# Folding the B and C channels' convolution tile onto both partition halves

## The chip, the core and the metric

The kernel runs on one core of one Trainium2 chip. The metric is the time of one execution on the device in microseconds. The engines are TensorE (PE, with its weight loads PEld), VectorE (DVE), ScalarE (ACT), GpSimd (POOL) and SyncE (SP). A profile of one execution is read beside the times.

## What is computed

Sixteen images of 192 channels and 32 x 32 pixels pass through a convolutional state-space layer, then attention, then a mixture of four experts. The part that matters here is the first layer, cut to its core:

```python
zxbcdt = useq @ in_proj_w.T                       # 192 -> 384 (z) + 448 (xBC) + 12 (dt)
xBC = depthwise_3x3(xBC) + conv_b                 # 448 = 384 (x) + 32 (B) + 32 (C) channels
xBC = silu(xBC)
y = chunk_scan(x, dt, A, B, C) + D * x            # 8 chunks of 128 tokens
out = (layernorm(y) * norm_w + norm_b) * z @ out_proj_w.T
```

Each of the 448 channels is convolved on its own with a 3 x 3 kernel, zeros around the picture.

## The kernel before

One loop runs over the images. Channels lie on the 128 partitions and the 1024 pixels of an image along them, so the 448 convolved channels make `CONV_TILES` = 4 tiles: three full ones for x (`G` = 3) and a fourth with B on partitions 0 to 31 and C on 32 to 63. The other 64 partitions of the fourth tile hold nothing that is used, and their taps have zero weights.

TensorE projects each tile in two halves of 512 pixels, `("proj", m, 0)` and `("proj", m, 1)`, into a ring of three PSUM banks. ScalarE copies each half into `x_pad[:, m % 2]`, a picture with one border row above and below and a pitch of 33 (`projected`, `out_of`, line 899). GpSimd writes the borders' zeros once an image (lines 814 to 816). VectorE then runs nine taps over the tile, all of 1024 elements: the first multiplies the window by a per-channel weight (line 616), the other eight multiply and add to `xs[:, m]` (line 618). Each tap waits for the one before. ScalarE applies silu with the bias in place (line 932). The order on VectorE is tile 0, one expert's outputs (`add_outputs`, lines 481 and 489), tile 1, `time_steps(1)`, tile 2, `time_steps(2)`, tile 3, `time_steps(3)`, one more `add_outputs`. On ScalarE it is: silu of tile 0 and 1, the copies of tile 3 and of the six halves of z, a logarithm for the time steps (line 957), silu of tile 2, silu of tile 3.

After the last silu TensorE starts the chunk scan, a loop over 8 chunks of 128 tokens. It transposes x (line 1098), sums the decays (lines 1159 and 1162), copies C four times and transposes B into bank `c4` (lines 1164 and 1165), which VectorE copies to `c_b` (line 636), multiplies C by B (line 1189) and builds the decay matrices from `ramp` (line 1193). TensorE also runs the experts of the image before in between (lines 1047 to 1077): two groups of six units of them during the first three convolution tiles. Every engine has its own instruction stream; semaphores count each fill and each read of a PSUM bank.

Of the kernel before, what the change touches and what calls it, by code (L numbers as in the profile page):

```python
# [7 lines left out]
P = 128  # L8
# [3 lines left out]
ACT = mybir.ActivationFunctionType  # L12
# [5 lines left out]
IMG = 32  # L18
TOK = IMG * IMG
CH = TOK // P  # L20
HALVES = 2
HTOK = TOK // HALVES
CPH = CH // HALVES
REST = C_MODEL - P
D_INNER = 2 * C_MODEL
D_STATE = 32
HEADDIM = 32
NH = D_INNER // HEADDIM
G = D_INNER // P
# [9 lines left out]
PAD = IMG + 2  # L39
PITCH = IMG + 1  # L40
# [6 lines left out]
CONV_TILES = G + 1  # L47
# [105 lines left out]
def hybrid_block(nc, images, ins, out):  # L153
    ctx = ExitStack()
    with ctx:
        def sb(name, shape, dt=F32, scope=ctx):
            return scope.enter_context(nc.sbuf_tensor(name, shape, dt))
# [17 lines left out]
        conv_w = sb("conv_w", [P, CONV_TILES, 9])  # L175
        conv_b = sb("conv_b", [P, CONV_TILES])
# [8 lines left out]
        ident = sb("ident", [P, P])  # L185
        upper = sb("upper", [P, P])
        strict = sb("strict", [P, P])
        c_copies = sb("c_copies", [2 * D_STATE, P])
        earlier = sb("earlier", [P, EXPERTS, EXPERTS])
        gather_o = sb("gather_o", [P, AD + 1])  # L190
        ident_h = sb("ident_h", [P, P], BF16)
# [4 lines left out]
        acc = sb("acc", [P, 2, TOK])  # L196
# [17 lines left out]
        c_b = [x1[:, 7, 0:P + D_STATE], x1[:, 4, 0:P + D_STATE]]  # L214
# [11 lines left out]
        xs = sb("xs", [P, CONV_TILES, TOK], F32, ssm)  # L226
# [6 lines left out]
        x_pad = sb("x_pad", [P, 2, PAD * PITCH + 2], F32, part)  # L233
# [45 lines left out]
        def bank(name):  # L279

            b = FILLS[name][1]
            return front_ps[:, b] if b < 4 else h_ps[:, b - 4]
# [15 lines left out]
        S = {name: ctx.enter_context(nc.semaphore(name)) for name in PER}  # L298
# [8 lines left out]
        def at(it, name, n):  # L307


            return it * PER[name] + (FIRST.get(name, 0) + n)  # L310
# [5 lines left out]
        def full(it, name):  # L316

            return at(it, "filled", FILLS[name][0] + 1)

        def reader(name):  # L320

            return S["drained_" + FILLS[name][2]]

        def read(it, name):

            return at(it, "drained_" + FILLS[name][2], RANK[name] + 1)
# [16 lines left out]
        def window(m, row, col, rows=IMG):  # L343

            at = row * PITCH + col
            return x_pad[:, m % 2, at:at + rows * PITCH].rearrange("p (a b) -> p a b", b=PITCH)[:, :, 0:IMG]

        def tok(c):
            return slice(c * P, (c + 1) * P)

        def half(n):
            return slice(n * HTOK, (n + 1) * HTOK)


        staged = [(w_in, 0, W_ALL, ins["w_in"]), (w_qkv, 0, 3 * C_MODEL, ins["w_qkv"]),
# [75 lines left out]
        def _(dve):  # L431
# [16 lines left out]
            for k, (t, c0, n, src) in enumerate(staged):  # L448
                dve.wait_ge(raw_in[k % 2], 16 * (k // 2 + 1))
                if t is w_2:  # L450
                    raw = w_raw[:, k % 2, 0, 0:n].rearrange("p (a b) -> p a b", a=HT)
                    w = w_2[:, c0 * HT:(c0 + 1) * HT, :]
                    a, b = raw[:, :, 0:P], raw[:, :, P:C_MODEL]
# [54 lines left out]
            def front(it, experts):  # L508
# [51 lines left out]
                ps = bank(("gn_mean",))  # L560
# [47 lines left out]
                dve.wait_ge(S["pad_zero"], at(it, "pad_zero", 1))  # L608
                for m in range(CONV_TILES):
                    dve.wait_ge(reader(("proj", m, 1)), read(it, ("proj", m, 1)))  # L610
                    acc = xs[:, m, :].rearrange("p (a b) -> p a b", a=IMG)
                    for t in range(9):
                        win = window(m, t // 3, t % 3)
                        w = conv_w[:, m, t:t + 1]
                        if t == 0:
                            last = v.tensor_scalar(acc, win, w, None, ALU.mult)
                        else:
                            last = v.scalar_tensor_tensor(acc, win, w, acc, ALU.mult, ALU.add)  # L618
                        if t < 8:
                            link(last)  # L620
                    last.then_inc(S["conv_done"], 1)
                    if experts and m == 0:
                        add_outputs(it, 0)
                    if m > 0:
                        time_steps(m)
# [7 lines left out]
                for c in range(CH + 1):  # L633
# [3 lines left out]
                    if c > 0:  # L637
                        dve.wait_ge(S["filled"], full(it, ("y", c - 1)))
                        ps = bank(("y", c - 1))
# [11 lines left out]
                    if c < CH:  # L651
# [15 lines left out]
                        for g in range(G):  # L667
                            dve.wait_ge(reader(("d", c, g)), read(it, ("d", c, g)))
                            a = att[:, g * HPG:(g + 1) * HPG, :]
# [100 lines left out]
                other = pr.unsqueeze(2).to_broadcast([P, CH, EXPERTS, EXPERTS])  # L770
# [103 lines left out]
        def _(act):  # L874
            s = nc.scalar
# [20 lines left out]
            def front(it, experts):  # L896
# [25 lines left out]
                def projected(m):  # L922
                    for n in range(HALVES):
                        ps = bank(("proj", m, n))
                        if m < CONV_TILES:
                            out_of(("proj", m, n), window(m, 1 + n * IMG // 2, 1, IMG // 2), ps.rearrange("p (a b) -> p a b", b=IMG))
                        else:
                            out_of(("proj", m, n), z_t[:, m - CONV_TILES, half(n)], ps)

                def silu(m):  # L930
                    act.wait_ge(S["conv_done"], at(it, "conv_done", m + 1))
                    s.activation(xs[:, m, :], xs[:, m, :], ACT.Silu, bias=conv_b[:, m:m + 1]).then_inc(S["silu_done"], 1)  # L932

                if experts:
                    for u in range(4, HT):
# [103 lines left out]
        def _(pe):  # L1039
            mm = nc.tensor.matmul  # L1040
# [53 lines left out]
            def front(it, experts):  # L1094
# [55 lines left out]
                for c in range(CH + 1):  # L1150
                    if c < CH:
                        ps = bank(("xt", c))
                        transposed(("xt", c), [(ps[:, g * P:(g + 1) * P], xs[:, g, tok(c)], P) for g in range(G)])

                        pe.wait_ge(reader(before(("decay", c))), freed(it, ("decay", c)))
                        pe.wait_ge(S["rep_ready"], at(it, "rep_ready", c + 1))
                        ps = bank(("decay", c))
                        for g in range(G):
                            mm(ps[:, g * P:(g + 1) * P],
                               da_rep[:, g * P:(g + 1) * P],  # L1160
                               upper[:], start=True, stop=True)
                        mm(ps[:, D_INNER:D_INNER + NH], strict[:], da_t[:, c, :], start=True, stop=True).then_inc(S["filled"], 1)
                        pe.wait_ge(reader(before(("c4", c))), freed(it, ("c4", c)))
                        mm(bank(("c4", c))[:, 0:P], c_copies[:], xs[0:2 * D_STATE, G, tok(c)], start=True, stop=True)
                        nc.tensor.transpose(bank(("c4", c))[:, P:P + D_STATE], xs[0:D_STATE, G, tok(c)],
                                            ident[0:D_STATE, 0:D_STATE]).then_inc(S["filled"], 1)
                    if c > 0:
                        b = c - 1
                        ps = bank(("y", b))
                        pe.wait_ge(reader(before(("y", b))), freed(it, ("y", b)))  # L1170
                        pe.wait_ge(S["sbd_ready"], at(it, "sbd_ready", 1 + b * HPG))
                        for g in range(G):
                            pe.wait_ge(S["att_ready"], at(it, "att_ready", b * G + g + 1))
                            mm(ps[:, g * P:(g + 1) * P], state_bd[:, g, :], c_dec[:, g, :], start=True, stop=False, skip_group_check=True)  # L1174
                            for r in range(HPG):
                                h = g * HPG + r
                                last = mm(ps[r * HEADDIM:(r + 1) * HEADDIM, g * P:(g + 1) * P], x_dt[:, h, :], att[:, h, :],  # L1177
                                          start=False, stop=True, skip_group_check=True)
                        if c < CH:
                            for r in range(HPG):  # L1180
                                last = mm(ps[r * D_STATE:(r + 1) * D_STATE, D_INNER:D_INNER + G * HEADDIM], c_b[b % 2][:, P:P + D_STATE],
                                          x_w[:].rearrange("p (g r) q -> p g r q", g=G)[:, :, r, :], start=True, stop=True,
                                          skip_group_check=True)
                        last.then_inc(S["filled"], 1)
                    if c < CH:
                        if c > 0:
                            pe.wait_ge(S["att_ready"], at(it, "att_ready", c * G))
                        pe.wait_ge(reader(("c4", c)), read(it, ("c4", c)))
                        mm(bank(("cb", c))[:, 0:P], xs[0:D_STATE, G, tok(c)], c_b[c % 2][0:D_STATE, 0:P], start=True, stop=True).then_inc(S["filled"], 1)
                        pe.wait_ge(S["ramp_ready"], at(it, "ramp_ready", c + 1))  # L1190
                        for g in range(G):
                            pe.wait_ge(reader(before(("d", c, g))), freed(it, ("d", c, g)))
                            mm(bank(("d", c, g)), strict[:], ramp[:, g * HPG:(g + 1) * HPG, :], start=True, stop=True).then_inc(S["filled"], 1)  # L1193
# [11 lines left out]
                for c in range(CH):  # L1205
                    if c % CPH == 0:
                        pe.wait_ge(S["gated"], at(it, "gated", (c // CPH + 1) * G))
                    ps = bank(("x1", c))
# [114 lines left out]
                for c in range(CH):  # L1323
                    pe.wait_ge(reader(("split2", c // CPH, 1)), read(it, ("split2", c // CPH, 1)))
                    ps = bank(("t2", c))[:, 0:C_MODEL]
# [3 lines left out]
                for n in range(HALVES):  # L1329
                    pe.wait_ge(reader(("t2", n * CPH + CPH - 1)), read(it, ("t2", n * CPH + CPH - 1)))  # L1330
                    for b in range(2):
                        ps = bank(("t2t", n, b))
# [87 lines left out]
```

## Time and profile before

| what | value |
|---|---|
| median of 3 runs | 7308.36 us (7301.77 to 7309.77) |
| profiled execution | 7306.24 us |
| its span, first to last instruction | 7304.3 us |
| mean granted TensorE clock | 0.874 |
| busy: PE, DVE, ACT, POOL | 87%, 55%, 46%, 21% |
| VectorE's taps (lines 616 and 618) | 48.0 + 736.2 us |
| ScalarE's silu (line 932) | 73.6 us |

The span is that of the profiled execution; the 1.9 us around it are start and end. A busy share is a mean over stages of different kinds, so it does not say which engine sets the end of a stage. A granted clock of 1.00 is 2.4 GHz and 0.50 is 1.2 GHz.

### The profile page before, as it was taken

The numbers are of one execution on the slowest core, as the hardware profiler recorded it, in microseconds if no ns is written. First come the engines' busy times: TensorE is split into PE (matmuls) and PEld (weight loads), VectorE is DVE, ScalarE is ACT, GpSimd is POOL, SyncE is SP. The second block draws the span as 40 slices with busy tenths as digits, with TensorE's granted clock in tenths as the row PEclk, the third lists the DMA queues.
The fourth block names the chain that finished last, engine by engine and source line by source line (L and its number), as shares of the span: only waits on it lengthen the run. The fifth ranks groups of instructions, "written<-read, shape, count | busy, mean of one in ns | idle before, by whom it ended". The sixth has DMA issues, their size and how long they took to land.

```text
span 7304.3 us, 107767 instructions
## 1 busy us (share of the span) xinstructions
PE 6346.2 (87%) x34224; PEld 4380.5 (60%) x34224; DVE 4033.2 (55%) x8392; ACT 3342.9 (46%) x5542; POOL 1516.5 (21%) x1572
## 2 busy tenths in 40 slices
PE   4778989889898898988989898898988989889898
PEld 3455656656566565666656566565665656666566
DVE  6555465554745546465464655546555465554642
ACT  2334535445353444635435454353544535444364
POOL 1012122121222112221212211212212122221223
PEclk8778889798897988979889898888979889798898
DMA  1000000000000000000000000000000000000000
GB/s 51 5 8 5 12 7 3 11 8 11 5 3 11 7 11 5 5 8 7 11 5 11 7 3 11 5 11 7 3 10 8 11 5 3 11 7 11 5 5 6
DMA packets 24094, 62.01 MB, mean 8 GB/s; under 512 B 5074, under 2 KB 5908, under 8 KB 23444
## 3 DMA queue, kind: packets, MB, share of 16 engines
q1 hardware_dynamic: 23444, 53.99, 2.5%
q8 instruction: 329, 5.39, 0.3%
q14 instruction: 321, 2.63, 0.1%
HBM read 41.39 MB, written 12.58 MB: 7 GB/s over the span
## 4 chain that ended last, share of the span: by engine, by line
PE 69%; DVE 18%; issue 6%; ACT 6%; DMA 0%; POOL 0%; DVEq 0%; SPq 0%; ACTq 0%; POOLq 0%
PE h_ps L1047 11%; PE front_ps L1047 9%; DVE xs L618 8%; PE front_ps L1098 6%; PE front_ps L1271 6%; PE front_ps L1193 5%; PE front_ps L1255 5%; PE h_ps L1242 3%; PE front_ps L1284 3%; PE front_ps L1174 2%; PE front_ps L1211 2%; PE front_ps L1177 2%; DVE mx L713 2%; PE y_ps L1076 2%; PE y_ps L1073 1%
## 5 line engine op out<-in xcount | busy, mean ns | idle before, releaser
L806 POOL TENSOR_TENSOR h_lo<-h_raw,h_hi 128x512 fp32r<-128x512 f32 x768 | 1064.4, 1394 | 3978.4 <-ACT h_hi L889 3975.8
L1047 PE MATMUL h_ps<-ffn_in,w 128*128 128x512 f32 x3840 | 1085.9, 422 | 85.0 <-DVE mx L713 48.3
L1047 PEld LDWEIGHTS h_ps<-ffn_in,w 128*128 128x128 f32 x3840 | 762.4, 203 | 299.9 <-DVE mx L713 71.3
L888 ACT ACTIVATE h_raw<-h_ps,b 128x512 f32<-128x512 f32 x768 | 529.1, 689 | 677.5 <-PE y_ps L1077 485.8
L713 DVE TENSOR_REDUCE mx<-h_ps 128x1 f32<-128x512 f32 (+3 forms) x1152 | 589.8, 553 | 354.4 <-PE h_ps L1242 284.9
L618 DVE SCALAR_TENSOR_TENSOR xs<-x_pad,conv_w,xs 128x1024 f32<-128x1024 f32 x512 | 736.2, 1438 | 18.3
L899 ACT ACTIVATE probs<-front_ps 128x512 f32<-128x512 f32 (+3 forms) x1152 | 505.5, 489 | 508.4 <-PE front_ps L1258 359.7
L481 DVE SCALAR_TENSOR_TENSOR y_ps<-y_ps,b,gate_rows 128x512 f32<-128x512 f32 x256 | 181.4, 754 | 664.1 <-PE y_ps L1077 664.1
L889 ACT ACTIVATE h_hi<-h_ps,b 128x512 fp32r<-128x512 f32 x768 | 526.1, 685 | 0.0
L899 ACT ACTIVATE att<-front_ps 128x512 f32<-128x512 f32 x384 | 229.4, 597 | 632.2 <-PE front_ps L1193 632.2
L1271 PE MATMUL front_ps<-probs,v_tok 128*32 128x512 f32 (+3 forms) x2304 | 494.7, 507 | 0.0
L1271 PE MATMUL front_ps<-probs,ones 128*32 128x512 f32 (+3 forms) x2304 | 494.7, 507 | 0.0
L1255 PEld LDWEIGHTS front_ps<-q_t,k_t 98*128 98x128 f32 x1152 | 215.2, 195 | 438.5 <-ACT probs L899 333.2
L1242 PE MATMUL h_ps<-k_t,q_t 96*128 96x512 f32 (+3 forms) x1152 | 416.4, 425 | 57.3 <-DVE mx L713 28.5
L1255 PE MATMUL front_ps<-q_t,k_t 98*128 98x512 f32 (+3 forms) x1152 | 434.7, 431 | 33.6 <-ACT probs L899 33.6
L1193 PE MATMUL front_ps<-ramp,strict 128*128 128x512 f32 x768 | 433.0, 684 | 0.0
L1098 PE MATMUL front_ps<-ident,xs 128*128 128x128 f32 x768 | 131.4, 297 | 258.5 <-ACT xs L932 231.2
L1047 PE MATMUL front_ps<-x_hat,w_in 128*128 128x512 f32 x1120 | 308.9, 432 | 53.8 <-ACT x_pad L899 31.6
L1076 PE MATMUL y_ps<-h_lo,w 128*128 128x512 f32 x768 | 307.8, 401 | 14.5 <-POOL h_lo L806 14.4
L728 DVE RECIPROCAL o_rec<-front_ps 128x8 f32<-128x8 f32 x96 | 20.0, 208 | 530.5 <-PE front_ps L1284 530.5
L1098 PEld LDWEIGHTS front_ps<-ident,xs 128*128 128x128 f32 x768 | 95.8, 150 | 353.2 <-issue 270.4
L1072 PE MATMUL y_ps<-h_hi,w 128*128 128x512 f32 x768 | 306.6, 399 | 0.0
(221 smaller groups left out, 12126.0 us busy)
## 6 DMA issues: line engine op xcount, KB each, us to landing
x_raw<-x_dram SPq DMA_DIRECT2D x16, 512.0 KB, 3.9
x_raw<-x_dram SPq DMA_DIRECT2D x32, 256.0 KB, 4.8
x_res<-x_dram SPq DMA_DIRECT2D x16, 512.0 KB, 3.8
out_dram<-acc SPq DMA_DIRECT2D x32, 256.0 KB, 2.0
x<-group_mean_dram SPq DMA_DIRECT2D x16, 256.0 KB, 2.8
x_res<-x_dram SPq DMA_DIRECT2D x16, 256.0 KB, 4.5
out_dram<-acc SPq DMA_DIRECT2D x32, 128.0 KB, 2.3
w_raw<-w_dram SPq DMA_DIRECT2D x4, 768.0 KB, 4.9
```

Of the source, the lines that this page charges most:

```text
L618: last = v.scalar_tensor_tensor(acc, win, w, acc, ALU.mult, ALU.add)
L713: v.reduce_max(mx[:, k:k + 1], bank(("max", h, k))[:, 0:n], AXX).then_inc(S["drained_dve"], 1)
L806: p.tensor_tensor(h_lo[:, u % 2, :], h_raw[:, u % 2, :], h_hi[:, u % 2, :].bitcast(F32), ALU.subtract).then_inc(S["h_lo_ready"], 1)
L888: s.activation(h_raw[:, u % 2, :], up_ps(u), ACT.Gelu, bias=b1[:, col:col + 1])
L889: s.activation(h_hi[:, u % 2, :], up_ps(u), ACT.Gelu, bias=b1[:, col:col + 1]).then_inc(S["h_hi_ready"], 1)
L899: s.activation(dst, src, func, **kw).then_inc(S["drained_act"], 1)
L1047: last = mm(dst, l, r, start=start and i == 0, stop=stop and i == 4)
L1098: last = nc.tensor.transpose(dst, src, ident[0:k, 0:k])
L1193: mm(bank(("d", c, g)), strict[:], ramp[:, g * HPG:(g + 1) * HPG, :], start=True, stop=True).then_inc(S["filled"], 1)
L1242: last = mm(ps[:, 0:n], q_t[0:3 * AD, h % 2, tok(t)], k_t[0:3 * AD, h % 2, c0:c0 + n], start=True, stop=not diagonal)
L1255: last = mm(ps[:, 0:n], k_t[0:3 * AD + 2, h % 2, tok(t)], q_t[0:3 * AD + 2, h % 2, c0:c0 + n], start=True, stop=not diagonal)
L1271: last = mm(o[r:r + AD, :], w, probs[:, k % 4, 0:n], start=k < 3, stop=k in (4, 10, 11), skip_group_check=True)
```

## The change

The fourth tile is folded. The upper half of the picture (rows 0 to 15) lies on partitions 0 to 63 and the lower half (rows 16 to 31) on partitions 64 to 127, so that B, C of the upper half and B, C of the lower half fill the 128 partitions, and a tap or silu of this tile works on 512 elements. ScalarE's copy of each projected half goes to its own partition half, as 64 partitions by 512. Each half needs one row of the other at the seam: an extra activation per half copies that row of 32 elements to the other partition half, and one more clears the row below the lower half, because the border that GpSimd wrote lies further down. The weights and biases of the 64 channels are given twice. In the chunk scan chunks 0 to 3 read partitions 0 to 63 of the folded tile and chunks 4 to 7 partitions 64 to 127 (`bc`); the constant `c_copies` grows to 128 rows for this.

```diff
+        def bc(c):
+            return c // CPH * 2 * D_STATE, slice(c % CPH * P, (c % CPH + 1) * P)
...
-                    acc = xs[:, m, :].rearrange("p (a b) -> p a b", a=IMG)
+                    rows = IMG if m < G else IMG // 2
+                    acc = xs[:, m, 0:rows * IMG].rearrange("p (a b) -> p a b", a=rows)
                     for t in range(9):
-                        win = window(m, t // 3, t % 3)
+                        win = window(m, t // 3, t % 3, rows)
...
-                        if m < CONV_TILES:
+                        if m == G:
+                            grid = x_pad[:, m % 2, 0:PAD * PITCH].rearrange("p (a b) -> p a b", b=PITCH)
+                            rows = slice(n * 2 * D_STATE, (n + 1) * 2 * D_STATE)
+                            other = slice((1 - n) * 2 * D_STATE, (2 - n) * 2 * D_STATE)
+                            src = ps[0:2 * D_STATE].rearrange("p (a b) -> p a b", b=IMG)
+                            act.wait_ge(S["filled"], full(it, ("proj", m, n)))
+                            s.activation(grid[rows, 1:1 + IMG // 2, 1:1 + IMG], src, ACT.Copy)
+                            if n == 1:
+                                s.activation(grid[rows, 1 + IMG // 2, :], grid[rows, PAD - 1, :], ACT.Copy)
+                            edge, at_row = (IMG // 2 - 1, 0) if n == 0 else (0, 1 + IMG // 2)
+                            s.activation(grid[other, at_row, 1:1 + IMG], src[:, edge, :], ACT.Copy).then_inc(S["drained_act"], 1)
+                        elif m < CONV_TILES:
...
-                    s.activation(xs[:, m, :], xs[:, m, :], ACT.Silu, bias=conv_b[:, m:m + 1]).then_inc(S["silu_done"], 1)
+                    n = TOK if m < G else HTOK
+                    s.activation(xs[:, m, 0:n], xs[:, m, 0:n], ACT.Silu, bias=conv_b[:, m:m + 1]).then_inc(S["silu_done"], 1)
...
-                        mm(bank(("c4", c))[:, 0:P], c_copies[:], xs[0:2 * D_STATE, G, tok(c)], start=True, stop=True)
-                        nc.tensor.transpose(bank(("c4", c))[:, P:P + D_STATE], xs[0:D_STATE, G, tok(c)],
-                                            ident[0:D_STATE, 0:D_STATE]).then_inc(S["filled"], 1)
+                        r, cols = bc(c)
+                        mm(bank(("c4", c))[:, 0:P], c_copies[r:r + 2 * D_STATE, :], xs[r:r + 2 * D_STATE, G, cols], start=True, stop=True)
+                        nc.tensor.transpose(bank(("c4", c))[:, P:P + D_STATE], xs[r:r + D_STATE, G, cols],
+                                            ident[r:r + D_STATE, r:r + D_STATE]).then_inc(S["filled"], 1)
...
-                        mm(bank(("cb", c))[:, 0:P], xs[0:D_STATE, G, tok(c)], c_b[c % 2][0:D_STATE, 0:P], start=True, stop=True).then_inc(S["filled"], 1)
+                        r, cols = bc(c)
+                        mm(bank(("cb", c))[:, 0:P], xs[r:r + D_STATE, G, cols], c_b[c % 2][r:r + D_STATE, 0:P], start=True, stop=True).then_inc(S["filled"], 1)
...
+    twice = np.concatenate([np.arange(D_INNER + 2 * D_STATE), np.arange(D_INNER, D_INNER + 2 * D_STATE)])
...
-    copies = np.zeros((2 * D_STATE, P))
-    copies[D_STATE + idx % D_STATE, idx] = 1
+    copies = idx[:, None] % (2 * D_STATE) == D_STATE + idx[None, :] % D_STATE
```

## Rows read from the trace of the kernel before

**Rows 1.** Parts 1 and 4 of the page of the whole span.

```profile
PE 6346.2 (87%) x34224; PEld 4380.5 (60%) x34224; DVE 4033.2 (55%) x8392; ACT 3342.9 (46%) x5542; POOL 1516.5 (21%) x1572
...
PE 69%; DVE 18%; issue 6%; ACT 6%; DMA 0%; POOL 0%; DVEq 0%; SPq 0%; ACTq 0%; POOLq 0%
```

**Rows 2.** Waits, whole span: who for whom, us, times, longest.

```profile
PE front_ps L1098 <- ACT xs L932: 231.2, 16, 15.3
...
ACT xs L932 <- DVE xs L618: 135.8, 16, 9.3
```

**Rows 3.** Chain of waits, image 11: start us, length, what.

```profile
5005.00 0.77 DVE xs L616
5005.79 1.30 DVE xs L618
...
5016.36 1.16 ACT xs L932
...
5017.63 0.91 PE front_ps L1098 x3
...
5023.72 5.42 PE front_ps L1193 x6
...
5034.02 3.02 PE front_ps L1193 x6
```

**Rows 4.** Busy time by stretch; us, then each engine, PEclk.

```profile
core 0: us, PE busy (x) PEld busy (x) DVE busy (x) ACT busy (x) POOL busy (x), PEclk, DMA share, GB/s
...
5005.00:5016.40 11.40, 0.00 (x0) 0.00 (x0) 11.11 (x10) 2.36 (x3) 0.00 (x0) 0.53 0.00 1
5002.70:5017.60 14.90, 0.00 (x0) 0.00 (x0) 14.35 (x18) 5.79 (x7) 0.00 (x0) 0.60 0.00 1
2320.10:2335.00 14.90, 1.63 (x7) 0.96 (x6) 14.35 (x18) 6.42 (x8) 0.00 (x0) 0.70 0.00 1
5017.60:5029.10 11.50, 9.88 (x23) 5.66 (x24) 5.45 (x13) 2.90 (x4) 2.88 (x4) 0.50 0.00 1
...
5036.80:5044.40 7.60, 7.60 (x61) 4.60 (x60) 5.21 (x16) 2.26 (x5) 3.39 (x7) 1.00 0.00 0
```

**Rows 5.** Groups of fourth tile, image 11: busy us, mean ns.

```profile
L618 DVE SCALAR_TENSOR_TENSOR xs<-x_pad,conv_w,xs 128x1024 f32<-128x1024 f32 x8 | 10.3, 1285 | 0.3
L932 ACT ACTIVATE xs<-xs,conv_b 128x1024 f32<-128x1024 f32 x2 | 2.3, 1148 | 9.0 <-DVE xs L618 9.0
...
L616 DVE TENSOR_SCALAR xs<-x_pad,conv_w 128x1024 f32<-128x1024 f32 x1 | 0.8, 753 | 0.1
```

**Rows 6.** Other VectorE groups, whole span, same columns.

```profile
L481 DVE SCALAR_TENSOR_TENSOR y_ps<-y_ps,b,gate_rows 128x512 f32<-128x512 f32 x256 | 181.4, 754 | 664.1 <-PE y_ps L1077 664.1
...
L682 DVE TENSOR_TENSOR z_t<-z_t,xs 128x512 f32<-128x512 f32 x96 | 66.1, 692 | 26.6 <-ACT xs L899 26.6
...
L600 DVE SCALAR_TENSOR_TENSOR x<-x 128x96 f32<-128x96 f32 x16 | 4.1, 258 | 0.6
...
L598 DVE TENSOR_SCALAR x<-x 128x96 f32<-128x96 f32 x16 | 3.3, 203 | 0.0
```

**Rows 7.** Other ScalarE groups, whole span, same columns.

```profile
L910 ACT ACTIVATE qkv_in<-front_ps 64x512 fp32r<-64x512 f32 x64 | 38.0, 594 | 16.4 <-PE front_ps L1098 16.4
...
L957 ACT ACTIVATE x<-x 128x96 f32<-128x96 f32 x16 | 4.5, 283 | 0.2
L1027 ACT ACTIVATE x<-x 128x32 f32<-128x32 f32 x16 | 3.7, 230 | 143.3 <-DVE x L765 143.3
```

**Rows 8.** Timeline, images 0 and 11: start us, us, instruction [idle before].

```profile
129.61 1.15 ACT L932 ACTIVATE xs<-xs,conv_b 128x1024 f32<-128x1024 f32 x1 [7.09 <-DVE xs L618]
...
5016.36 1.15 ACT L932 ACTIVATE xs<-xs,conv_b 128x1024 f32<-128x1024 f32 x1 [9.03 <-DVE xs L618]
...
5022.55 0.32 DVE L636 COPY x<-front_ps 128x160 f32<-128x160 f32 x1 [3.13 <-PE front_ps L1165]
```

More of the change, by code:

```diff
@@ L187, in hybrid_block @@
         strict = sb("strict", [P, P])
-        c_copies = sb("c_copies", [2 * D_STATE, P])
+        c_copies = sb("c_copies", [P, P])
         earlier = sb("earlier", [P, EXPERTS, EXPERTS])
@@ L1370 @@
     z_w, xbc_w, dt_w = np.split(w_in, [D_INNER, 2 * D_INNER + 2 * D_STATE], axis=1)
-    conv_fill = CONV_TILES * P - (D_INNER + 2 * D_STATE)
+    twice = np.concatenate([np.arange(D_INNER + 2 * D_STATE), np.arange(D_INNER, D_INNER + 2 * D_STATE)])
     qk = np.stack([a["L1_attn_W" + k].reshape(C_MODEL, AH, AD) for k in "qk"], axis=2).reshape(C_MODEL, 2 * C_MODEL)
@@ L1394 @@
         "b2": np.stack([a["L1_ffn_b2"][:, :P].T, np.concatenate([np.zeros((P - REST, EXPERTS)), a["L1_ffn_b2"][:, P:].T])], axis=1),
-        "conv_w": np.pad(a["L0_conv_conv_w"].reshape(-1, 9), ((0, conv_fill), (0, 0))).reshape(CONV_TILES, P, 9).transpose(1, 0, 2),
-        "conv_b": per_tile(np.pad(a["L0_conv_conv_b"], (0, conv_fill))),
+        "conv_w": a["L0_conv_conv_w"].reshape(-1, 9)[twice].reshape(CONV_TILES, P, 9).transpose(1, 0, 2),
+        "conv_b": per_tile(a["L0_conv_conv_b"][twice]),
         "skip_d": per_tile(np.repeat(a["L0_conv_D"], HEADDIM)),
```

## Prediction

> **What bounds the kernel now.** I began with the page's first and fourth part [rows 1]. TensorE is busy for 87% of the span and carries 69% of the chain that ended last; VectorE carries 18% of that chain, though it is busy for only 55%. So there are stretches in which VectorE, not TensorE, sets the end, and the question is whether the edited tile lies in one. The table of waits answers it [rows 2]: TensorE's transposes (line 1098) wait for ScalarE's silu (line 932) 16 times, once an image, 231.2 us in all, 14.45 us each. Silu in turn waits for the taps (line 618) 16 times, 135.8 us in all. The chain of waits for image 11 (counted from 0) shows the same stretch in order [rows 3]: the fourth convolution tile's first tap begins at 5005.00, its eight others follow at 5005.79, silu takes over at 5016.36 and TensorE's transposes for the first chunk at 5017.63. The windows confirm it [rows 4]: in the 11.4 us of the fourth tile TensorE has no instruction at all, GpSimd has none, and VectorE is busy for 11.11 us. The tile is therefore on the path that sets the end, in full, and each microsecond taken from its taps or from its silu lets TensorE start the chunks one microsecond earlier. The chunks that follow are TensorE's own (7.60 busy of 7.60 us in the chunk shown) and move as a block.
>
> **The taps.** Before, the tile costs one tap of the TENSOR_SCALAR kind (753 ns) and eight of the SCALAR_TENSOR_TENSOR kind (1285 ns), each on 1024 elements [rows 5]; the chain puts 1.30 us and a gap of some 20 ns on each of the eight [rows 3], and I leave the gaps as they are. After, each works on 512 elements. No tap of 512 elements is in the trace, so I bound it. From above: the same operation on 512 elements, with its operands in PSUM, takes 754 ns (line 481). From below: the two-input operation without the scalar, on 512 elements of SBUF, takes 692 ns (line 682). The same operation on 96 elements of SBUF takes 258 ns (line 600); a straight line from there to 1285 ns at 1024 gives 718 ns at 512 [rows 5, 6]. I take 718, since it rests on the same operation and memory. Each of the eight then saves 1.285 - 0.718 = 0.567 us (0.531 to 0.593), together 4.54 us (4.25 to 4.74). The first tap: from 203 ns at 96 elements (line 598) to 753 at 1024, the line gives 450 at 512, a saving of 0.30 us; half of the element-dependent part alone, with the strided rows costing what they cost now, gives about 0.26. I take 0.28. The sum is 4.8 us an image.
>
> The Trainium skill ("VectorE: DVE Perf Modes", section "The TRN2 errata", on SBUF-source operations) speaks against part of this: there is a fixed cost per instruction, so half the elements is not half the time, and it gives (N + 151) / 0.96 ns for a two-input fp32 operation, 691 ns at 512 and 1224 at 1024. The trace agrees at 512 (692) and is 61 ns longer for the tap of 1024 [rows 5, 6]. By the page a tap would save 533 ns and the whole change some 4 us less over the run than I forecast.
>
> **Silu.** It falls from 1148 ns [rows 5] to 512 elements. From 283 ns at 96 elements (line 957, without a bias operand) the line to 1148 gives 671; one 0.05 us longer, since the bias is read too, gives 720. I take 0.70, a saving of 0.45 us (0.43 to 0.48) [rows 5, 7]. Silu starts when the taps end and TensorE waits for it, so this counts in full. Taps and silu together: 5.2 us an image, with bounds 4.9 and 5.5.
>
> **What is added, and its cover.** ScalarE's two copies of the fourth tile's projection shrink from 128 to 64 partitions, still 512 elements: the row for 64 partitions that moves data between partition halves takes 594 ns (line 910), so nothing changes there [rows 7]. Three small activations come on top (two edge rows of 32 elements, one row of zeros of 33). Nearest is 230 ns for 32 elements (line 1027); bounds are zero, if they overlap, and 594 ns, if a small one costs as much as a large one. I take 0.23 each, 0.7 us in all, up to 1.8. They delay the copies of z, the Ln step and the third silu on ScalarE, and, through the three PSUM banks that these copies free, TensorE's last projections. All of that ends early: ScalarE sits idle for 9.03 us before the fourth silu in image 11 and for 7.09 us in image 0 [rows 8]. With the taps 4.8 us shorter, 4.2 and 2.3 us remain, against 0.7. So I cost them at nothing; if that cover were gone, they would cost their excess over it. The wait for the edge row holds the copies of z behind it on ScalarE, and TensorE's projections wait for those, inside the same cover.
>
> After silu, the next work that could be late is VectorE's: the time-step operations and the addition of an expert's outputs stand between the last tap and the copy of line 636. There VectorE is idle for 3.13 us [rows 8]; silu's 0.45 us less leaves 2.7, so it stays hidden. The matmuls that now read partitions 64 to 127 in the upper four chunks keep their shapes; I cost them at nothing, since nothing in the trace separates rows by where they start, and at most a few tenths of a microsecond an image. The larger constant table is read once, before the first image.
>
> **TensorE's clock.** In image 11 the granted clock averages 0.60 while TensorE waits 14.9 us: it fell to 1.2 GHz about 3 us into the wait and stayed there for the whole first chunk, 0.50 over 11.5 us; then it is 1.00 [rows 4]. The six matmuls of line 1193 take 5.42 us there and 3.02 in the next chunk [rows 3]. The shorter wait, 14.9 - 5.2 = 9.7 us, is still far longer than 3 us, so I expect the fall and the slow first chunk to stay. But where the clock changes against the work is not fixed: in the image that ends its wait at 2335 it averages 0.70, a fall some 3 us later [rows 4]. If a rise moves by 3 us in either direction in every image, it is worth 1.5 us of TensorE's time each, 24 us over the run.
>
> **The sum.** The profiled execution took 7306.24 us, 1.9 more than its span and 2.1 less than the median of the three runs. 16 images x 5.2 = 83 us off gives 7223. The bounds of taps and silu make 7218 to 7228; with the clock's 24 us either way, 7194 to 7252.
>
> **The rivals.**
> *The taps do not shorten.* If a tap's length came from something other than its elements, only silu's 0.45 x 16 = 7 us would be left: 7299, within 0.2%. Against it speaks 258 ns at 96 elements beside 1285 at 1024 [rows 5, 6]. 0.04.
> *A cover runs out.* ScalarE reaches the fourth silu late. It decides from 4.2 us of added work; three activations at 594 ns make 1.8. At 2 us each, 1.8 us of the gain is lost an image: 7252. 0.05.
> *The clock holds.* With the shorter wait TensorE keeps 2.4 GHz, and the first chunk's 9.88 busy us halve: another 4.9 us an image, 7145. Against it: the fall comes 3 us into the wait and 9.7 us of waiting remain [rows 4]. The Trainium skill ("TensorE: Matmul & The Clock Gate", section "What's actually happening") has the throttled clock as the default that activity releases; by that rule a wait without any matmul cannot hold it, and the trace agrees. 0.03.
> *The clock rises later, and the kernel is slower.* If the earlier start makes the rise come after the third chunk instead of the first, two chunks of 7.6 us [rows 4] run at half rate: 15.2 - 5.2 = 10 us lost an image, 7466. It decides from 10.4 us of delay, where the half rate eats 5.2 us. Against it: the chunks' matmuls are the same ones, and they brought the clock back within the first chunk. 0.04.
> The forecast keeps 0.84.
>
> **How the numbers follow.** What a measurement of this kernel can tell from no change is about 0.2%, 15 us. Faster by more than that: the forecast, the lost cover and the held clock, 0.84 + 0.05 + 0.03 = 0.92; within it 0.04; slower 0.04. The predicted time is the forecast's, 7223. The range takes 7194 to 7252 and reaches to 7190 and 7260 for a cover lost in part.
>
> **What would show it.** Each step can be seen in the profile of the changed kernel: eight fourth-tile taps near 0.72 us and one near 0.47; silu's fourth instance near 0.70; TensorE's wait for silu down from 14.45 to near 9 us an image; ScalarE's idle time before that silu near 3.5 us; the first chunk still at clock 0.50. The prediction is wrong if TensorE's wait ends on anything but silu, if the first chunk's clock differs, or if half-clock stretches elsewhere in the image grow or shrink by several microseconds.

## The result and the profile after

The folded kernel takes 7197.6 us in the median (7195.6 to 7201.0, four runs) against 7309.1 before: a ratio of 0.985 with an interval of 0.983 to 0.987, so 1.5% faster. That lies inside the range, and 25 us below the predicted 7223. The profiled execution has a span of 7197.5 us, 106.8 less than before.

The page's first and fourth part, to be read beside [rows 1]:

```profile
PE 6318.9 (88%) x34224; PEld 4365.3 (61%) x34224; DVE 3956.4 (55%) x8392; ACT 3349.9 (47%) x5590; POOL 1520.6 (21%) x1572
...
PE 69%; DVE 19%; issue 6%; ACT 5%; DMA 0%; POOL 0%; DVEq 0%; SPq 0%; ACTq 0%; POOLq 0%
```

VectorE lost 77 us of busy time and TensorE 27, although TensorE runs the same 34224 matmuls. The second figure is the first sign that more happened than shorter taps.

The waits that answer to [rows 2] (columns: who, for whom, us, times, longest):

```profile
PE front_ps L1115 <- ACT xs L949: 154.3, 16, 10.2
...
ACT xs L949 <- DVE xs L623: 65.6, 16, 4.6
```

TensorE waits 9.64 us an image for silu, where it waited 14.45. ScalarE still waits 4.1 us for the last tap, so nothing that was added to ScalarE is late.

The groups of the fourth tile in image 11 (busy us, mean ns, idle before), which answer to [rows 5]:

```profile
L623 DVE SCALAR_TENSOR_TENSOR xs<-x_pad,conv_w,xs 128x512 f32<-128x512 f32 x8 | 6.0, 752 | 0.3
...
L949 ACT ACTIVATE xs<-xs,conv_b 128x512 f32<-128x512 f32 x1 | 0.7, 723 | 4.2 <-DVE xs L623 4.2
L621 DVE TENSOR_SCALAR xs<-x_pad,conv_w 128x512 f32<-128x512 f32 x1 | 0.5, 486 | 0.1
```

ScalarE's copies of the folded tile in the same image (timeline: start us, us), where the three small activations take 0.19, 0.23 and 0.19 us:

```profile
4923.26 0.58 ACT L936 ACTIVATE x_pad<-front_ps 64x512 f32<-64x512 f32 x1
4923.84 0.19 ACT L940 ACTIVATE x_pad<-front_ps 64x32 f32<-64x32 f32 x1
4923.94 0.58 ACT L936 ACTIVATE x_pad<-front_ps 64x512 f32<-64x512 f32 x1
4924.53 0.23 ACT L938 ACTIVATE x_pad<-x_pad 64x33 f32<-64x33 f32 x1
4924.77 0.19 ACT L940 ACTIVATE x_pad<-front_ps 64x32 f32<-64x32 f32 x1
```

The chain of waits in image 11 (start us, length, what), beside [rows 3]:

```profile
4932.24 0.50 DVE xs L621
4932.77 0.76 DVE xs L623
...
4939.06 0.73 ACT xs L949
4939.92 0.91 PE front_ps L1115 x3
...
4946.01 4.60 PE front_ps L1212 x6
```

The order is the same. What differs beyond the taps and silu is the last line: the six matmuls of line 1212 (1193 before), which the edit does not touch, take 4.60 us instead of 5.42. Windows of the same stretches as in [rows 4], TensorE's wait and the 11.5 us from silu's end, and one over 13 images, from the first tap of image 2 to that of image 15 (before: the first fence; after: the second; the number ahead of the DMA share is the granted clock):

```profile
938.00:6750.28 5812.28, 5126.62 (x27809) 3547.21 (x27808) 3260.95 (x6773) 2725.96 (x4511) 1234.70 (x1274) 0.88 0.03 8
```

```profile
926.39:6649.98 5723.59, 5102.40 (x27809) 3532.47 (x27808) 3198.88 (x6773) 2731.76 (x4550) 1239.55 (x1274) 0.89 0.03 8
...
4939.90:4951.40 11.50, 9.90 (x31) 6.28 (x32) 5.97 (x15) 3.48 (x5) 3.50 (x5) 0.58 0.00 1
4929.90:4939.90 10.00, 0.25 (x2) 0.00 (x0) 9.45 (x17) 5.41 (x7) 0.00 (x0) 0.63 0.00 1
```

The clock still falls during the wait (0.63), and the first chunk still starts at 1.2 GHz. But its 11.5 us now average 0.58 instead of 0.50: 11.5 x 0.08 / 0.5 = 1.8 us fewer at half rate, worth 0.9 us of work. An image takes 5723.59 / 13 = 440.3 us, before 5812.28 / 13 = 447.1: 6.8 us less, of which the taps and silu account for 5.0.

Where the 6.8 us lie, from the traces: the time between the starts (or ends) of the named instructions (by their lines in the kernel before), mean over images 1 to 14, in us.

| stretch of an image | before | after | difference |
|---|---|---|---|
| first tap of tile 0 to first tap of tile 3 | 43.26 | 43.29 | 0.03 |
| to the end of the fourth silu | 12.50 | 7.54 | -4.96 |
| to the first matmul of line 1193 | 6.14 | 6.15 | 0.01 |
| the six of the first chunk | 5.49 | 4.66 | -0.83 |
| to the last of line 1193 in the eighth chunk | 53.60 | 53.40 | -0.20 |
| to the first output projection (line 1211) | 18.58 | 18.38 | -0.20 |
| output projection | 13.43 | 13.43 | 0.00 |
| to the first head's normalisation (line 728) | 67.77 | 67.32 | -0.45 |
| the other heads | 157.57 | 157.79 | 0.22 |
| to the gates | 44.20 | 43.75 | -0.45 |
| to the next image's first tap | 24.60 | 24.60 | 0.00 |
| an image | 447.14 | 440.32 | -6.82 |

One stretch holds 4.96 us, the part of taps and silu: 79 us over 16 images, where 83 were forecast. The other 1.9 us, some 27 of the 106.8 us, are spread over stretches in which the edit changes nothing but the partitions that some of the chunks' matmuls read.

### The profile page after: what moved, and what is told of

It is laid out like the page before. It is cut to its first block, busy times and chain, and to the rows that moved or that the text cites. A ratio compares the mean times of both kernels' runs of the same rounds, so it can differ in the third digit from the quotient of the medians.

```text
span 7197.5 us, 107815 instructions
## 1 busy us (share of the span) xinstructions
PE 6318.9 (88%) x34224; PEld 4365.3 (61%) x34224; DVE 3956.4 (55%) x8392; ACT 3349.9 (47%) x5590; POOL 1520.6 (21%) x1572
## 4 chain that ended last, share of the span: by engine, by line
PE 69%; DVE 19%; issue 6%; ACT 5%; DMA 0%; POOL 0%; DVEq 0%; SPq 0%; ACTq 0%; POOLq 0%
PE h_ps L1064 11%; PE front_ps L1064 9%; DVE xs L623 9%; PE front_ps L1115 6%; PE front_ps L1290 6%; PE front_ps L1212 5%; PE front_ps L1274 5%; PE h_ps L1261 4%; PE front_ps L1303 3%; PE front_ps L1192 2%; PE front_ps L1230 2%; PE front_ps L1195 2%; DVE mx L718 2%; PE y_ps L1093 1%; PE y_ps L1089 1%
## 5 line engine op out<-in xcount | busy, mean ns | idle before, releaser
L623 DVE SCALAR_TENSOR_TENSOR xs<-x_pad,conv_w,xs 128x1024 f32<-128x1024 f32 (+1 forms) x512 | 671.6, 1312 | 18.3
L1089 PE MATMUL y_ps<-h_hi,w 128*128 128x512 f32 x768 | 307.0, 400 | 0.0
L1090 PE MATMUL y_ps<-h_hi,w 128*128 128x512 f32 x768 | 304.7, 397 | 0.0
L1091 PE MATMUL y_ps<-h_hi,w 128*128 128x512 f32 x768 | 304.1, 396 | 0.0
```

## The experiments

Theory A: the further 1.9 us an image come from TensorE's clock, whose rises and falls do not move with the work one for one, so that an earlier start changes how much of the later work runs at 1.2 GHz. Theory B: they belong to some other part of the fold. All times are medians, beside runs of the kernel before on the same chip (7303 to 7305 us).

**Long taps in the folded layout.**

```diff
-                    rows = IMG if m < G else IMG // 2
+                    rows = IMG
```

> The folded kernel, but the fourth tile's nine taps run over 1024 elements again, the second 512 of which nothing reads; silu stays at 512, and ScalarE's small activations and the split of the chunks over two partition halves stay. Theory A (taps and silu give 4.96 us an image directly, the other 1.9 us an image come from TensorE's clock, which rises earlier against the work): the taps take back 4.5 us an image and the clock's share goes with them; only silu's 0.43 x 16 = 7 us stays, about 7300, with 10 us either way for the clock. Theory B (the other 1.9 us an image come from some other part of the fold, the reads from the upper partitions or ScalarE's new order): 1.9 + 0.43 us an image stay, about 7270.

Measured 7279.9, ratio 0.996 (0.995 to 0.998). The tap went back to its old price, and ScalarE's wait for it rose to 141.5 us (the waits of this kernel):

```profile
PE front_ps L1115 <- ACT xs L949: 230.1, 16, 14.7
ACT xs L949 <- DVE xs L623: 141.5, 16, 9.2
```

The time misses theory A's 7300 by more than its margin and lies nearer to B. The trace does not side with B: images take about 444.3 or 446.8 us, mostly by turns. In the short ones the clock rises some 9 us after silu and the six matmuls take 4.2 us, in the long ones some 12 us and 5.5 us, with the same fold in both. If the fold's other parts cost nothing, as the next run shows, silu's 0.42 us an image (7 us over the run) brought 24 us with the clock's changes. By its time this run does not tell the theories apart.

**Half the picture, without the fold.** The kernel before, with the edit's `rows` and `n` in taps and silu, and the chunks reading the upper half:

```diff
-                        mm(bank(("cb", c))[:, 0:P], xs[0:D_STATE, G, tok(c)], c_b[c % 2][0:D_STATE, 0:P], start=True, stop=True).then_inc(S["filled"], 1)
+                        mm(bank(("cb", c))[:, 0:P], xs[0:D_STATE, G, tok(c % CPH)], c_b[c % 2][0:D_STATE, 0:P], start=True, stop=True).then_inc(S["filled"], 1)
```

> The kernel before, not folded, whose fourth tile does taps and silu on the upper half of the picture alone; the lower half is left out, and the lower four chunks read the B and C of the upper four. No small activation, no read from the upper partitions. Theory A: the same time as the folded kernel, 7198 with 6 us either way, and the clock rises some 10 us after the fourth silu, as in the folded kernel. Theory B: only the direct 4.96 us an image, about 7227.

Measured 7197.4, ratio 0.985 (0.983 to 0.987): the folded kernel's time to 0.2 us, 440.3 us an image, with none of the fold's other parts. Theory B falls here: shorter taps and silu are enough for the whole gain. The run also shows that the small activations and the reads from the upper partitions cost nothing that can be measured.

**Delays on the path.** The folded kernel with its first tap repeated 1, 2, 4 or 10 times; each repetition writes the same values and the next tap waits for it, 0.52 us.

```diff
-                    for t in range(9):
+                    for t in [0] * (2 if m == G else 0) + list(range(9)):
```

> The folded kernel with the fourth tile's first tap done three times instead of once: two more instructions of 512 elements, 2 x 0.52 = 1.04 us an image on the chain ahead of silu. Theory A: the clock's rise does not move with the work one for one, so part of the 1.04 us comes back in the first chunk at 2.4 GHz: 7198 to 7208. Theory B (a straight sum): 7198 + 16.6 = 7214.

> The folded kernel with its first tap done twice: one more instruction of 512 elements, 0.52 us an image on the chain ahead of silu. Two more of them gave 49 us where a straight sum gave 17. Theory A (the clock's changes pull the images' period to a few values, 440.3 and 443.5 us so far, and a small delay is swallowed until the next value is reached): 7198 to 7206. Theory B (time grows evenly, only three times as fast as the delay): half of 49, 7222.

> The folded kernel with four more taps of 512 elements, 2.08 us an image. Theory A: the period stays where two more taps put it, 443.5 to 443.8 us, and the time at 7245 to 7253. Theory B (even growth at 3 us for each us): 7198 + 98 = 7296. A straight sum from the folded kernel: 7231.

> The folded kernel with ten more taps of 512 elements, 5.2 us an image: as much as the fold takes from taps and silu (4.96) and 0.24 more. The fold itself stays whole. Theory A (the 28 us beyond taps and silu are the clock's and come with the time alone): everything is given back, 7302 to 7312, and the clock rises 11.7 to 12.1 us after the fourth silu again. Theory B (they belong to another part of the fold): 7198 + 83 = 7281.

| more taps | added on the path, us an image | straight sum, us | measured, us (lowest to highest) | an image, us |
|---|---|---|---|---|
| 0 | 0 | 7198 | 7197.6 (7195.6 to 7201.0) | 440.3 |
| 1 | 0.52 | 7206 | 7204.2 (7201.0 to 7205.0) | 440.8 |
| 2 | 1.05 | 7214 | 7246.8 (7229.0 to 7249.2) | 443.7 |
| 4 | 2.09 | 7231 | 7250.6 (7247.5 to 7252.2) | 443.7 |
| 10 | 5.23 | 7281 | 7305.0 (7299.6 to 7309.9) | 447.2 |

The medians are on no straight line. The second repeated tap cost 43 us, the third and fourth together 4. One of the four runs with two more taps took 7229.0 us, 16 us or more below the other three, so that step is not equally high in every run. I had expected 7198 to 7208 with two more taps and was wrong: I had thought that the clock would soften the delay, and the time grew by three times as much. It is not that the clock then costs more than in the kernel before: that kernel's 7304 us less 79 for taps and silu and plus 17 for the delay make 7242. With two more taps the clock's gain is gone. One tap does not tell a straight sum from steps; four do: 7250.6 against 7231, and against 7296 for even growth. Ten more taps put back a little more path than the fold takes away (5.23 against 4.96 us), with the fold whole, and give 7305.0, ratio 1.000 (0.999 to 1.001) to the kernel before. So the 27 us come and go with the time at which silu ends, not with the fold.

The window of 11.5 us from silu's end shows the clock's part. With two, then four, then ten more taps (one fence a kernel, columns as in [rows 4]):

```profile
4973.30:4984.80 11.50, 9.89 (x23) 5.67 (x24) 5.87 (x14) 2.90 (x4) 2.87 (x4) 0.50 0.00 1
```

```profile
4977.35:4988.85 11.50, 9.91 (x26) 5.90 (x27) 5.84 (x14) 3.07 (x5) 2.94 (x5) 0.53 0.00 1
```

```profile
5015.50:5027.00 11.50, 9.89 (x26) 5.86 (x27) 5.87 (x14) 3.06 (x5) 2.91 (x5) 0.52 0.00 1
```

All three are below the folded kernel's 0.58, and near the 0.50 of before. With ten more taps the clock rises 11.0 to 11.7 us after silu in the images after the first; I had expected 11.7 to 12.1. It is 9.4 to 10.2 in the folded kernel, and 11.4 to 12.1 in the kernel before.

**The clock kept up.** First, matmuls that nothing reads on TensorE while it waits for silu:

```diff
+                pe.wait_ge(reader(before(("decay", 0))), freed(it, ("decay", 0)))
+                for _ in range(36 if experts else 28):
+                    mm(bank(("decay", 0)), w_qkv[:, 0, 0:P], w_qkv[:, 0, 0:512], start=True, stop=True)
                 pe.wait_ge(S["silu_done"], at(it, "silu_done", CONV_TILES))
```

> The folded kernel with matmuls that nothing reads on TensorE while it waits for the fourth silu (36 an image, 28 in the first, 128 x 128 by 512 columns on constant weights, into the bank of the next decay). Theory A: if the granted clock stays at 2.4 GHz into the first chunk, the six matmuls of line 1212 there go from 4.66 us to 3.02 and the work ahead of them from about 3.9 us of busy time at half rate to half of it: 2.5 to 3.5 us an image, 7142 to 7158, unless later stretches give some of it back. Theory B, in which the half clock of the first chunk is not on the path: 7198, no change.

Measured 7195.4, no gain. TensorE's timeline shows why (start us, us, instructions):

```profile
4919.76 8.45 PE L1168 MATMUL front_ps<-w_qkv 128*128 128x512 f32 x36 [0.69 <-ACT z_t L904]
4928.86 0.55 PE L1115 MATMUL front_ps<-ident,xs 128*128 128x128 f32 x3 [0.65 <-ACT xs L949]
4930.57 0.91 PE L1179 MATMUL front_ps<-upper,x 128*128 128x128 f32 x6 [1.17 <-POOL x L830]
...
4933.40 5.49 PE L1215 MATMUL front_ps<-ramp,strict 128*128 128x512 f32 x6
```

The transposes and the decays ran at 2.4 GHz (0.55 and 0.91 us instead of 0.90 and 1.62), but in that light work the clock fell, and the six matmuls took 5.49 us. From silu to the first of them 1.41 us were won; 0.53 us of it went in the six, and the rest in later stretches, to the same 440.3 us an image (mean from image 2 on). Image 1 is the exception: there the clock held, the six took 2.94 us, and the image took 436.7 us.

Then the same in the light work too: 40 in the wait, and, on a free bank, 6 after the first chunk's transposes and 3 ahead of its product of C and B.

```diff
+                def idle_work(n):
+                    for _ in range(n):
+                        mm(bank(("d", 0, 1)), w_qkv[:, 0, 0:P], w_qkv[:, 0, 0:512], start=True, stop=True)
+                pe.wait_ge(reader(before(("d", 0, 1))), freed(it, ("d", 0, 1)))
+                idle_work(40 if experts else 32)
                 pe.wait_ge(S["silu_done"], at(it, "silu_done", CONV_TILES))
...
+                        if c == 0:
+                            idle_work(6)
...
+                        if c == 0:
+                            idle_work(3)
```

> The folded kernel with matmuls that nothing reads on TensorE in three places: 40 while it waits for the fourth silu (32 in the first image), 6 after the first chunk's transposes and 3 ahead of that chunk's product of C and B. In the run with matmuls in the first place alone the clock stayed at 2.4 GHz until the transposes and fell in the light work that follows, so that line 1193's six matmuls took 5.19 us again. Theory A: with the gaps filled the clock stays up, the six take 3.0 us, and silu to the end of the six falls from 10.8 to some 7.8 us: 3 us an image, 7150, or 7143 if the period takes its next lower value. Theory B: the clock falls in the light work all the same: 7190 to 7200.

Measured 7161.6, ratio 0.980 (0.979 to 0.982): faster than both kernels, 36 us less than the folded one.

```profile
4919.95 0.55 PE L1115 MATMUL front_ps<-ident,xs 128*128 128x128 f32 x3 [0.70 <-ACT xs L949]
4920.25 1.62 PE L1168 MATMUL front_ps<-w_qkv 128*128 128x512 f32 x6
...
4923.22 0.97 PE L1168 MATMUL front_ps<-w_qkv 128*128 128x512 f32 x3
4924.12 0.48 PE L1218 MATMUL h_ps<-x,xs 32*128 32x128 f32 x2
4924.53 2.94 PE L1222 MATMUL front_ps<-ramp,strict 128*128 128x512 f32 x6
```

The window from silu's end in this kernel:

```profile
4919.95:4931.45 11.50, 11.50 (x83) 7.81 (x83) 6.75 (x16) 3.97 (x6) 4.82 (x6) 1.00 0.00 1
```

The clock is 1.00 and the six matmuls take 2.94 us, here and in all 16 images. So the half clock of the first chunk is on the path. From silu to the end of the six 3.07 us an image are won, 49 us over the run; the run shows 36 and is 12 us above the 7150 that I expected, so later stretches gave some of it back.

Last, the kernel before with the same idle matmuls, so that the first chunk is equal on both sides:

```diff
-                idle_work(40 if experts else 32)
+                idle_work(56 if experts else 49)
```

> The kernel before, not folded, with the matmuls that nothing reads in the same three places (56 an image in the wait, 49 in the first image, 6 and 3 in the first chunk), so that the first chunk runs at 2.4 GHz in both kernels. Theory A (taps and silu give 4.96 us an image and the clock's share in the first chunk is equal now): the folded kernel with these matmuls took 7161.6, so 7161.6 + 79 = 7241, with 12 us either way for the clock's changes later in the image. Theory B (the whole 4.96 + 1.9 us belong to the fold): 7161.6 + 110 = 7272.

Measured 7253.5, ratio 0.993 (0.991 to 0.994): 92 us above the folded kernel with idle matmuls, just past theory A's margin and well short of B's 110. It is no clean comparison: in images 1, 2, 3, 14 and 15 the clock still fell in the light work after silu, and the six took 5.1 to 5.2 us. The four of these whose whole length the trace has (1, 2, 3 and 14) take 447.1 us on average, as in the kernel before. In images 4 to 13 the six take 2.94 us as in the folded kernel with idle matmuls, and an image takes 443.4 us against 437.9 there. These 5.5 us are near the 4.96 of taps and silu and well below the 6.8 of the whole fold. This trace is of the slowest of the four runs (7267.4, the fastest 7247.9), so the count of such images holds for it alone.

## Why the prediction was right, and where it missed

**The place.** Right: the fourth tile was on the path in full, and the wait of TensorE for silu fell by what taps and silu lost (14.45 - 9.64 = 4.81 us, and 4.96 in the table).

**The taps.** Mis-sized: I took 718 ns and they take 752, my upper bound (754, line 481). The 96-element row that I drew the line through differs from a tap in two ways: its operands are contiguous, while a tap reads 16 or 32 rows of a padded picture, and its scalar is a constant, while a tap's is read per partition. No run separates the two; line 481, with a scalar per partition and no padded rows, takes 754, but reads PSUM. With 752 the eight save 0.533 us each, 4.26 us. The Trainium skill's formula for an fp32 tensor_tensor addition ("VectorE: DVE Perf Modes", section "The TRN2 errata") makes 691 ns at 512 elements and, as an estimate from it, 1224 at 1024. The taps are 61 ns longer than that at both sizes (752 and 1285), so the formula's difference, 533 ns, is what the trace measures. The first tap takes 486 ns, a saving of 0.27 (I took 0.28).

**Silu.** 723 ns where I took 0.70, a saving of 0.43 us. Together 4.96 us an image instead of 5.2: 79 us, not 83.

**What was added.** Right, and hidden: 0.61 us of small activations against my 0.7, and 4.1 us of cover left where I had expected 3.5. The run on half the picture confirms that they cost nothing. The copy of line 641 still follows an idle time, 2.71 us in image 11; I had worked out 2.7.

**The clock.** The step that failed is the one that let the rise move "by 3 us in either direction" and so put the clock's part at zero, with 24 us either way. Two of its facts held: the clock falls during the shorter wait, and the first chunk starts at 1.2 GHz. But the rows behind the 3 us show a fall of the clock that moves, not a rise. In the kernel before the fall comes 8.7 to 12.5 us ahead of silu's end, while the rise comes 11.4 to 12.1 us after it in images 1 to 15. After the fold the rise comes 9.4 to 10.2 us after silu, some 1.9 us earlier in nearly every image, and later stretches gained with it. That is one shift for all images, not a scatter about zero, and the part measured 27 us, just outside the bound. The delays show that its size hangs on when silu ends. Counted from the kernel before (7304 us) less taps and silu, it is 27 us without a delay and 29 with one more tap; with two, four and ten it is within 8 us of nothing. No symmetric margin describes that.

Two of my own signs of being wrong came: the first chunk's clock is 0.58 and not 0.50, and the time at 1.2 GHz shrank elsewhere too, from 59.0 to 54.0 us an image between the last head and the next image's fourth tile (means over images 2 to 14), where only 0.4 us of time went with it. That the measured time lies inside the range is in part luck: the clock's part was past its bound, but taps and silu stood at the low end of theirs, and the two made up for each other.

**The rivals.** That the taps would not shorten, that a cover would run out, that the clock would hold or rise later: none came. The fourth is nearest to what happened, with the opposite sign.

What stays open is why, with these delays, the mean image of the five profiled executions takes 440.3 to 440.8, 443.7 or 447.2 us, values some 3.4 us apart. The runs show that the clock's changes shift against the work and that time is won or lost there: 0.83 of the 1.9 us lie in the six matmuls of the first chunk. Which of the later stretches decides the rest is not tested.

## What to carry to other kernels

A convolution tile that fills half the partitions is worth folding where its taps are on the path, and the saving is the element time alone (0.53 us for 512 fp32 elements here); the fixed part of each instruction stays. Where TensorE's clock falls in a wait of every iteration, a saving or a delay ahead of the restart does not come out one for one: 1.05 us an image cost 49 us over 16 images, and the next 1.05 us cost 4. So a change is compared at several small delays before its size is put down to its own parts, and where the half clock of the restart lies on the path, matmuls that nothing reads can carry the clock up to the first heavy ones (36 us here); whether they do in every image is read from the trace.

## What the runs showed of the hardware

Keeping TensorE busy in the wait alone was worth nothing (7195.4 against 7197.6 us): the clock stayed at 2.4 GHz through 8.45 us of idle matmuls, fell in the light work after them (transposes, decays and gaps), and the heavy matmuls that followed began at 1.2 GHz, in all images but the first two. Nine more matmuls in that light work, with four more in the wait, kept it in all 16 images; in the kernel before, with the same nine, the first chunk's six ran at 2.4 GHz in 11 of 16. And ten more taps of 512 elements gave back 107 us, where their own 5.23 us an image make 84.
